# A one-core transformer layer: beginning and passage to the experts reordered, register loop unrolled

## The diff under test

At the beginning tile 0 is normalised wholly on VectorE, tile 1 is loaded into `x_res`, W_U is split in four column parts, and the fillers go from (10, 18, 16) to (3, 3, 1, 2, 5), the first two of them float32 matmuls of 256 columns. Later tiles of x are loaded from ScalarE's queue, and the slot table is filled from GpSimd's. All steps are written out. At the passage tiles 14 and 15 are both normalised on VectorE, tile 14 is placed and scattered ahead of the last normalisation, weight splits move behind it, and the expert rows are loaded ahead of five of expert 1's eight chunks.

```diff
-RESTS_FIRST = (10, 18, 16)
-RESTS = ((9, 2, 0, 0, 5, 6, 0), (4, 2, 18, 11, 5, 38, 7))
+RESTS_FIRST = (3, 3, 1, 2, 5)
+RESTS = ((9, 2, 0, 0, 4, 4, 0), (4, 2, 18, 6, 5, 38, 3))
...
         def each_step(eng, step):
-            for i in range(-1, 4):
-                step(i, i // 2, i % 2, True, True, i >= 0, i >= 1, i >= 2)
-            with eng.Fori(2, TILES // 2 - 1) as k:
-                for p in range(2):
-                    step(2 * k + p, k, p, True, True, True, True, True)
-            for i in range(TILES - 2, TILES + 2):
-                step(i, i // 2, i % 2, False, i < TILES - 1, i < TILES, i <= TILES, True)
+            for i in range(-1, TILES + 2):
+                step(i, i // 2, i % 2, i < TILES - 2, i < TILES - 1, 0 <= i < TILES, 1 <= i <= TILES, i >= 2)
...
# SyncE, beginning
             sp.dma_start(x_ahead[:], x[0:P, :]).then_inc(x_ahead_in, 16)
+            sp.dma_start(cst[:], consts).then_inc(consts_in, 16)
             load_proj(0)
-            sp.dma_start(cst[:], consts).then_inc(consts_in, 16)
+            sp.dma_start(x_res[:], x[P:2 * P, :]).then_inc(x_second_in, 16)
...
# SyncE, passage
-            for kk in range(4):
+            sp.wait_ge(att_done, TILES)
+            for kk in NATIVE:
                 load_chunk(1, kk, 1)
+            load_chunk(1, 0, 1)
             for n in range(2):
                 sp.wait_ge(scattered[n], 16 * (TILES // 2))
...
-            sp.wait_ge(att_done, TILES)
-            for kk in range(4, CHUNKS):
+            for kk in SPLIT[1:]:
                 load_chunk(1, kk, 1)
...
# TensorE, product with W_U
-                    if straight and i == -1:
-                        pe.wait_ge(proj_lo, 1)
                     for hc in range(C):
+                        if straight and i == -1:
+                            pe.wait_ge(wu_lo, 1 + hc)
...
# TensorE, start
+            for _ in range(RESTS_FIRST[0]):
+                pe.matmul(scores_ps[:, 0:2 * P], ident, cst[:, 0:2 * P], start=True, stop=True)
             pe.wait_ge(ln_hat[0], 1)
             transpose4(tr_b, hat).then_inc(p_tr, 1)
-            pe.wait_ge(p_hi, 1)
-            keep_clock(RESTS_FIRST[0])
+            for _ in range(RESTS_FIRST[1]):
+                pe.matmul(scores_ps[:, 0:2 * P], ident, cst[:, 0:2 * P], start=True, stop=True)
...
# ScalarE
+                if ahead2 and i >= 0 and i + 3 < TILES:
+
+                    act.wait_ge(ln_hat[0], i + 3)
+                    act.dma_start(x_ahead[:], x[(i + 3) * P:(i + 4) * P, :]).then_inc(x_ahead_in, 16)
...
+            def w_u_high(part):
+                n = slice(part * P, (part + 1) * P)
+                hi(W_U[:, 0, :, n], proj_raw[0][:, :, n], proj_in[0], 16, wu_hi, scale=WS)
...
# VectorE, step 17 (TILES + 1), then steps 16 and 17
                 if straight and i == TILES + 1:
-                    chunk_low(0, SPLIT[1])
+                    place(i - 3, q)
...
+                if back1:
+                    lo(flat(x2_t, 1), tr_b[:, :], flat(x2_t, 0), x2_hi, i, x2_lo)
+                if not straight or 3 <= i <= TILES:
+                    place(i - 3, q)
+                if straight and i >= TILES:
+
+                    dve.wait_ge(ln_mv[2], i - 1)
+                    rstd_guess(dve, 2, i - 2, row[:, p, D:D + 2])
...
-                    chunk_low(0, SPLIT[0] if i == TILES else SPLIT[2])
+                if straight and i == TILES:
+
+                    chunk_low(0, SPLIT[0])
...
# GpSimd
+                if isinstance(i, int) and 1 <= i <= 2:
+
+                    pool.wait_ge(s_done, i + 1)
+                    for n in range(8 * (i - 1), 8 * i):
+                        pool.dma_start(slot_table[n * P:(n + 1) * P, :], fill).then_inc(filled, 16)
...
                 if isinstance(i, int) and i == TILES + 1:
+                    scatter_row(i - 3, *neighbour(k, p, -3))
```

More of the change, by code:

```diff
@@ L204, in program @@
         proj_in = [sem(f"proj_in{n}") for n in range(4)]
+        wg_in = sem("wg_in")
+        last_issued = sem("last_scatter_issued")
+        x_second_in = sem("x_of_second_tile_in")
+        wu_hi, wu_lo = sem("w_u_parts_hi"), sem("w_u_parts_lo")
         proj_hi = sem("proj_hi")
@@ L399, in load_proj @@
                 sp.dma_start(proj_raw[n], w.rearrange("(c p) d -> p c d", p=P)).then_inc(proj_in[n], 16)
-            def load_ahead(t):
-                sp.wait_ge(ln_hat[0], t)
-                sp.dma_start(x_ahead[:], x[bass.ds(t * P, P), :]).then_inc(x_ahead_in, 16)
             sp.dma_start(x_ahead[:], x[0:P, :]).then_inc(x_ahead_in, 16)
+            sp.dma_start(cst[:], consts).then_inc(consts_in, 16)
             load_proj(0)
-            sp.dma_start(cst[:], consts).then_inc(consts_in, 16)
+            sp.dma_start(x_res[:], x[P:2 * P, :]).then_inc(x_second_in, 16)
+            sp.dma_start(b_raw[:], b_col).then_inc(b_in, 16)
             load_ctx_t(0, 0)
-            sp.dma_start(b_raw[:], b_col).then_inc(b_in, 16)
-            sp.dma_start(wg_raw[:], wg.rearrange("(c p) e -> p c e", p=P)).then_inc(b_in, 16)
-            load_ahead(1)
+            sp.dma_start(wg_raw[:], wg.rearrange("(c p) e -> p c e", p=P)).then_inc(wg_in, 16)
+            sp.wait_ge(ln_hat[0], 1)
+            sp.dma_start(x_ahead[:], x[2 * P:3 * P, :]).then_inc(x_ahead_in, 16)
             def load_smalls():
@@ L427, in step @@
                 straight = isinstance(i, int)
-                if ahead2 and not (straight and i < 1):
-                    load_ahead(i + 2)
                 if cur:
                     after(sp, x1_done, i)
+                    if straight and i == 0:
+                        sp.wait_ge(ln_hat[0], 2)
                     sp.dma_start(x_res[:], x[bass.ds(i * P, P), :]).then_inc(x_res_in, 16)
@@ L443, in step @@
                     load_ctx(1, 1)
[L444 to L448, removed]
                 if straight and i == -1:
                     load_ctx_t(1, 1)
-                    load_ahead(2)
                 elif ahead2:
@@ L569, in step @@
                     rest(0)
+                if straight and i == 0:
+                    pe.wait_ge(ln_hat[0], 2)
+                    transpose4(tr_b, hat).then_inc(p_tr, 1)
                 if cur:
@@ L589, in step @@
                     if straight and i == -1:
-                        keep_clock(RESTS_FIRST[1])
+                        keep_clock(RESTS_FIRST[2])
                 if back2:
@@ L625, in step @@
                     if straight and i == 0:
-                        keep_clock(RESTS_FIRST[2])
+                        keep_clock(RESTS_FIRST[3])
                 if back1:
@@ L630, in step @@
                     if straight and i == 1:
-                        pe.wait_ge(proj_lo, 3)
+                        pe.wait_ge(proj_lo, 2)
                     project(q_ps, W_Q, range(C)).then_inc(q_done, 1)
@@ L635, in step @@
                     transpose4(tr_a, att).then_inc(att_tr, 1)
+                    if straight and i == 0:
+                        keep_clock(RESTS_FIRST[4])
                 if back1:
@@ L638, in step @@
                     if straight and i == 1:
-                        pe.wait_ge(proj_lo, 4)
+                        pe.wait_ge(proj_lo, 3)
                     project(k_ps, W_K, (0, 1))
@@ L657, in step @@
                     if straight and i == 0:
-                        pe.wait_ge(proj_lo, 2)
+                        pe.wait_ge(proj_lo, 1)
                 for c in range(C):
@@ L661, in step @@
                         mm = three(of_ps[:, :], both(att_t, c, A), both(W_O, c, A), c == 0, c == C - 1)
-                    if ahead2 and c == 0:
+                    if ahead2 and c == 0 and not (straight and i == -1):
                         pe.wait_ge(ln_hat[0], i + 3)
@@ L746, in normalise @@
             def normalise(n, t, source, moments):
-                act.wait_ge(ln_shift[n], t + 1)
+                act.wait_ge(ln_shift[n], t if n == 0 else t + 1)
                 act.activation(hat[:], source, ACT.Identity, bias=minus_mean[:, n:n + 1],
@@ L753, in step @@
                 straight = isinstance(i, int)
+                if straight and i == 1:
+                    proj_high(2)
                 if back2:
@@ L788, in step @@
                     act.wait_ge(x2_tr, min(i, TILES) if straight else i)
-                    if not (straight and i == TILES + 1):
+                    if not (straight and i >= TILES):
                         normalise(2, i - 2, row[:, p, 0:D], row[:, p, D:D + 2])
@@ L805, in step @@
                         act.wait_ge(x3_tr, i - 1)
-                    normalise(0, i + 2, x_ahead[:], mv[:, 0])
+                    normalise(0, i + 2, (x_res if straight and i == -1 else x_ahead)[:], mv[:, 0])
                 if back1:
                     hi(qk[:, 1, :], k_ps[:, :], k_done, i, k_cast, scale=1.0 / WS)
+                if ahead2 and i >= 0 and i + 3 < TILES:
+                    act.wait_ge(ln_hat[0], i + 3)
+                    act.dma_start(x_ahead[:], x[(i + 3) * P:(i + 4) * P, :]).then_inc(x_ahead_in, 16)
```

(68 more changed lines are left out.)

## The program it belongs to

```python
x = x + xattn(layernorm(x), ctx, W, b)      # ctx: 32 x 512 x 512
x = x + attn(layernorm(x), Wq, Wk, fc1, fc2)
x = x + ffn(layernorm(x), Wg, bg, W1, b1, W2, b2)

def xattn(p, q, W, b):
    s = p @ (q @ W.T + b).T                  # per batch
    return relu(softmax(s) @ q @ W.T + b)
def attn(h, Wq, Wk, ...):                    # rotary embedding on bf16 q, k; one head
    o = sum(where(causal, exp(q @ k.T / sqrt(512)), 0), -1)
    return relu(o @ fc1_w.T + fc1_b) @ fc2_w.T + fc2_b
def ffn(x, ...):                             # 16 experts, D 512, H 2048, 128 places each
    score = softmax(x @ Wg + bg); gate, idx = max(score), argmax(score)
    # a token beyond an expert's 128 places gives 0
    return gate * (relu(buf[idx] @ W1[idx] + b1[idx]) @ W2[idx] + b2[idx])
```

## Where the time went without the edit

| what | us |
|---|---|
| time, median of 3 runs (825.31 to 825.50) | 825.41 |
| the profiled execution's own time | 825.31 |
| its span | 823.6 |
| TensorE matmul busy | 788.4 (96%) |
| VectorE busy | 539.9 (66%) |
| ScalarE busy | 396.0 (48%) |
| GpSimd busy | 142.6 (17%) |

### Profiler output for the unedited kernel

How to read it: one execution, slowest core, us unless ns; L and a number is a source line. 1 busy time by engine, 2 the same in 40 slices (tenths; PEclk the granted TensorE clock), 3 DMA queues, 4 the chain that set the end, 5 groups by cost and what they waited for, 6 DMA issues and landing times.

```text
span 823.6 us, 20494 instructions
## 1 busy us (share of the span) xinstructions
PE 788.4 (96%) x7831; PEld 519.6 (63%) x7831; DVE 539.9 (66%) x1161; ACT 396.0 (48%) x647; POOL 142.6 (17%) x380
## 2 busy tenths in 40 slices
PE   5899999999999999999889999999999999999995
PEld 3456666666665666565437767667777766677763
DVE  2265666665566656656776777757788777777880
ACT  2343333333333333334426666656666766766670
POOL 2211123333222223311220000001101010011110
PEclk9999999999999999999999999999999999999999
DMA  9999665566555655555259999949999999999930
GB/s 349 386 352 378 251 252 212 203 235 247 217 211 193 242 218 191 228 216 235 72 193 337 375 384 384 366 169 365 349 379 374 369 389 360 389 350 366 388 131 13
DMA packets 46661, 232.99 MB, mean 283 GB/s; under 512 B 9030, under 2 KB 9158, under 8 KB 22035
## 3 DMA queue, kind: packets, MB, share of 16 engines
q1 hardware_dynamic: 42770, 223.36, 72.0%
q0 software_dynamic: 3840, 8.93, 2.8%
HBM read 219.12 MB, written 16.84 MB: 286 GB/s over the span
## 4 chain that ended last, share of the span: by engine, by line
PE 76%; POOL 7%; DVE 6%; issue 5%; ACT 2%; DMA 2%; POOLq 1%; DVEq 0%; SPq 0%; ACTq 0%
PE out_fc_ps L710 13%; PE scores_ps L539 7%; PE out_fc_ps L509 5%; PE out_fc_ps L511 5%; PE out_fc_ps L510 5%; PE q_routing_ps L509 4%; PE q_routing_ps L511 4%; PE q_routing_ps L510 4%; PE k_self_scores_ps L511 4%; PE k_self_scores_ps L510 4%; PE k_self_scores_ps L509 4%; PE u_att_ps L622 3%; PE out_fc_ps L607 2%; PE transposes_a_ps L518 2%; PE u_att_ps L509 2%
## 5 line engine op out<-in xcount | busy, mean ns | idle before, releaser
L880 DVE SCALAR_TENSOR_TENSOR ions_then_split_chunks<-raw_weights,ions_then_split_chunks 128x2048 f16<-128x2048 f32 x64 | 145.4, 2285 | 57.7 <-ACT ions_then_split_chunks L837 57.3
L837 ACT ACTIVATE ions_then_split_chunks<-raw_weights 128x2048 f16<-128x2048 f32 x64 | 120.3, 1934 | 0.0
L509 PE MATMUL q_routing_ps<-ctions_then_expert_tiles,ions_then_split_chunks 128*128 128x128 f16 x512 | 87.8, 220 | 0.0
L510 PE MATMUL q_routing_ps<-ctions_then_expert_tiles,ions_then_split_chunks 128*128 128x128 f16 x512 | 87.7, 219 | 0.0
L511 PE MATMUL q_routing_ps<-ctions_then_expert_tiles,ions_then_split_chunks 128*128 128x128 f16 x512 | 87.7, 219 | 0.0
L880 DVE SCALAR_TENSOR_TENSOR text_then_split_chunks<-ntext_then_raw_weights,text_then_split_chunks 128x2048 f16<-128x2048 f32 x32 | 72.8, 2288 | 7.1 <-ACT text_then_split_chunks L837 7.1
L1191 POOL DMA_INDIRECT out<-ctions_then_expert_tiles x16 | 27.9, 1746 | 280.4 <-DVE ctions_then_expert_tiles L1123 165.6
L856 ACT ACTIVATE ctions_then_expert_tiles<-q_routing_ps,ctions_then_expert_tiles 128x128 f32<-128x128 f32 x128 | 37.4, 398 | 76.2 <-PE q_routing_ps L511 76.2
L856 ACT ACTIVATE ctions_then_expert_tiles<-k_self_scores_ps,ctions_then_expert_tiles 128x128 f32<-128x128 f32 x128 | 36.9, 382 | 56.2 <-PE k_self_scores_ps L511 56.2
L837 ACT ACTIVATE text_then_split_chunks<-ntext_then_raw_weights 128x2048 f16<-128x2048 f32 x32 | 61.3, 1935 | 0.0
L710 PE MATMUL out_fc_ps<-ntext_then_raw_weights,ctions_then_expert_tiles 128*128 128x512 f32 x128 | 56.3, 592 | 0.0
(11 more groups left out here) (208 smaller groups left out, 2174.3 us busy)
## 6 DMA issues: line engine op xcount, KB each, us to landing
raw_weights<-w SPq DMA_DIRECT2D x64, 1024.0 KB, 7.1
ntext_then_raw_weights<-w SPq DMA_DIRECT2D x48, 1024.0 KB, 7.0
ntext_then_raw_weights<-ctx_tr SPq DMA_DIRECT2D x16, 1024.0 KB, 6.7
ntext_then_raw_weights<-ctx SPq DMA_DIRECT2D x16, 1024.0 KB, 6.8
text_then_split_chunks<-ctx_tr SPq DMA_DIRECT2D x16, 1024.0 KB, 6.7
text_then_split_chunks<-ctx SPq DMA_DIRECT2D x16, 1024.0 KB, 6.8
text_then_split_chunks<-w SPq DMA_DIRECT2D x16, 1024.0 KB, 10.0
slot_table<-rows_for_slots SPq DMA_DIRECT2D x16, 258.0 KB, 10.8
```

What stands on the lines that cost most here:

```text
L509: pe.matmul(out_ps, left[0], right[0], start=first, stop=False)
L510: pe.matmul(out_ps, left[0], right[1], start=False, stop=False)
L837: act.activation(w_split[kk][:, 0], raw[kk], ACT.Copy, scale=WS).then_inc(w_hi[kk], 1)
L880: dve.scalar_tensor_tensor(out=dst, in0=src, scalar=scale, in1=high, op0=ALU.mult, op1=ALU.subtract).then_inc(done, 1)
```

## Forecast, written ahead of the run

The prediction took chains of waits at the beginning and the passage, not matmul work, to bound the kernel. It summed 825.4 - 9 - 6 to about 810 us, between 803 and 817.

## Timing with the edit

Faster: a run takes 1.7% less time than it did.

The changed kernel takes 811.56 us (median of 4 runs, 808.05 to 814.17), the kernel before 825.36 us in the same runs. The ratio is 0.9833, with an interval of 0.9800 to 0.9865, so it is 13.8 us faster. The profiled execution is the slowest of the four, 814.17 us, with a span of 812.3 us.

| stage | begins before, us | begins after, us | gained in it, us |
|---|---|---|---|
| beginning, to the scores of tile 2 | 0 | 0 | 6.1 |
| scores of tile 2 to those of tile 15 | 65.98 | 59.91 | 3.6 |
| scores of tile 15 to the first expert product | 368.71 | 359.01 | 4.0 |
| experts, to the end | 436.60 | 422.94 | -2.4 |
| end | 823.6 | 812.3 | 11.3 |

A forecast was written before the change was run, and what follows sets the result against it.

The forecast's parts named there:

- I give the unrolled loop nothing: Middle steps: writing out the register loop's steps was given no gain in the sum.
- The beginning, some 10 us less 1: Start of kernel: earlier first product and fewer fillers gain some 10 us, less 1 us if the table fill delays rsqrt.
- the earlier first product: Beginning: tile 0 normalised on VectorE and W_U split in quarters let the first product start earlier, 5 us.
- the fillers left out: Beginning: 3.7 us for 17 fillers gone and about 2 us of the 16, as other waits lie beneath.
- The half clock through the first two steps: Beginning: with most fillers gone TensorE might fall to half clock, some 20 us more, about 830 us; slower 0.06.
- The table fill on GpSimd's queue: Beginning: the slot table's fill might delay GpSimd's rsqrt steps, costing 1 us.
- The passage, some 6 us: Passage to the experts: earlier last scatter, moved split, earlier normalisation of tile 14 and fewer fillers gain some 6 us.
- The scatter freed of its predecessor: Passage: tile 14's scatter starts about 6 us sooner, so the last goes once its slot is there, 2.5 us.
- the filler term: Passage: seven fillers (2.83 us) become three, of which about 1.3 us shows.
- The earlier slot: Passage: moved split frees the last transposed copy, about 1 us; earlier normalisation of tile 14 gives about 1.5 us.
- What is gained ahead of the experts should stay: Expert stage: TensorE is nearly always busy there, so gains made ahead of it should remain.

## Review

### Why the prediction was right in its sum and wrong in its terms

The forecast was 810 us, from 803 to 817, and 811.56 us was measured. Several terms were wrong, and their errors cancelled, so that the sum came so near is in part luck. Its own terms add up to 9.7 and 6.3 us, which it took as 9 and 6.

- **The main cause.** TensorE's path became shorter in three stages: by 6.1 us before the scores of tile 2, by 3.6 us in the middle steps and by 4.0 us at the passage; the experts gave 2.4 us back in the profiled execution (span 823.6 to 812.3 us), which is the slowest of the four. The largest single cause that was shown by itself is the register loop: with only the steps written out the kernel took 820.62 us against 825.34 us (4.0 us less by the ratio of the runs), and the stretch from tile 4 to tile 15 took 253.00 us instead of 256.65 us.
- **"I give the unrolled loop nothing": failed.** It was worth 3.65 us. The steps ahead of the loop in the kernel before showed it: tiles 3 and 4 begin their scores 23.04 us apart (89.02 and 112.06 us), while from tile 4 to tile 15 a step takes 256.65 / 11 = 23.33 us. In the loop GpSimd's twenty small rsqrt instructions of a step took 8.85 us instead of 6.53 us, since between each two of them its sequencer waits for a count worked out from the loop's register; so the next tile of x was normalised late, and TensorE lost 0.32 to 0.40 us to it in each of the ten steps. That is read from the traces; a loop without these waits was not run. The Trainium skill, "Runtime: NRT & Kernel Launch", Instruction fetch mechanics, says that a taken branch to code outside the fetched window costs a fetch from memory before work goes on. The trace does not show that as the cause here: the loop branches once in two steps, and both steps are longer, at the same place.
- **The beginning, some 10 us less 1: the mechanism was wrong, the size 6.1 us.** The sum gave 5 us to the earlier first product; it came 3.4 us sooner (11.40 instead of 14.80 us), and with that start alone the kernel took 825.39 us, ratio 1.0004. It gave 5.7 us to the fillers left out. With 31 of them put back into the changed kernel the scores of tile 2 stayed at 59.65 us (59.91 us without). Neither alone was what the steps waited for. In the kernel before tile 2 of x was loaded only after tile 1 had been normalised, at 19.8 us, and was itself normalised at 39.1 us, just before step 0 ended at about 40 us; and tile 3 of x, issued at 38 to 40 us on SyncE's queue in the kernels that keep it there, took 16 to 19 us behind the context. In the changed kernel tile 1 has a buffer of its own, tile 2 is issued at 6.94 us, and tile 3 on ScalarE's queue at 31.4 us lands in 7.4 us. The parts pay only together: with the steps written out, x on ScalarE's queue and W_Q split later the scores of tile 2 came at 63.55 us, with the new start added at 64.52 us (with a stretch at half clock, 1.2 GHz, from 39.1 us on, which the other did not have), and only with tile 1's buffer too at about 59.7 us. The last figure is that of the changed kernel with 31 fillers put back: up to the scores of tile 2 it differs from the one at 64.52 us only in this buffer with the order of loads that follows from it, in where tile 1 is transposed, in five more fillers and in the queue of the table fill, which showed no effect. So some 4.9 us of the 6.1 us go with the buffer, given the other parts; the buffer without them was not tried.
- **What then bounds the beginning.** With the fillers gone TensorE waits 3.1 us for the context pair of tile 1 and, after that wait, runs the product in 5.35 us, in part at half clock, instead of 3.68 us; with 31 fillers put back it began the product 0.9 us later and ran it in 3.65 us at full clock, so for tile 2 the two came out even. The half clock through the first two steps, which the prediction named as the way to a slower kernel, did not come: up to the scores of tile 2 the granted clock is 0.97 in both kernels. The table fill on GpSimd's queue, to which the sum gave 1 us, showed no effect beyond the spread of runs.
- **The passage, some 6 us: 4.0 us.** The scatter freed of its predecessor was right: the last one waits 0.8 us after its slot instead of 3.3 us, as forecast 2.5 us. So was the filler term: from the rows' normalisation to the first product it takes 2.67 us instead of 4.09 us, 1.4 us for the forecast 1.3 us. The earlier slot fell short: counted from the scores of tile 15 it comes 1.2 us sooner, where the sum had 2.5 us for the moved split and the normalisation. The clock took the rest: in the profiled execution it is at half from 388.1 to 391.5 us, after a wait of 1.7 us; in the changed kernel with the table fill back on SyncE's queue, whose passage kept the full clock after the same wait, the slot comes 2.8 us sooner. Missing was what was put in instead: VectorE holds its splits until the last scatter is issued, and the rows, landed at 417.8 us, wait for it until 420.27 us. Without that hold the kernel took 809.74 us, and the way from slot to first product was 1.3 us shorter.
- **"What is gained ahead of the experts should stay": failed by 2.4 us in the profiled execution.** The granted clock of the first 24 us of the experts fell from 0.99 to 0.94, about 1 us: a stretch at half clock, 422.2 to 425.6 us, falls on products, where in the kernel before (433.8 to 437.2 us) it fell mostly on fillers. After the last output scatter was issued the end took 8.5 us (803.77 to 812.3) instead of 7.2 us (816.36 to 823.6); it is not always so, as with the table fill back on SyncE's queue it took 7.2 us. Over the four executions the time goes with the granted clock: 814.17 us at a mean of 0.989, 811.98 at 0.992, 811.13 at 0.993 and 808.05 at 0.997.

### What to carry to other kernels

Where several chains end within two microseconds of each other, leaving one out gives nothing; follow the chain of waits on to the next one before giving a term its price, above all through small loads that share a queue with large ones and through buffers that let only one tile be under way. Compare the length of a step in a register loop with that of the same step written out: both stood in the trace of the kernel before; then look for the one place in the step where the time goes, here a chain of small instructions that each wait. Where one engine is held back for another's sake, ask what is queued behind the hold.

### What the runs showed of the hardware

- In a register loop, GpSimd's twenty dependent instructions of 128 x 1 elements took 8.85 us, as each waits for a count worked out from the loop's register; written out, with the counts fixed, they took 6.53 us.
- A load of 256 KB took 16.8 us on SyncE's queue behind 1 MB loads, and 7.4 us on ScalarE's queue at a like point of the changed kernel; in the two kernels that kept the old order of the other loads it took 8.6 and 10.1 us. The Trainium skill, "DMA: Bandwidth & Descriptors", Queues, rings and completion order, says that each transfer engine goes round the queues that have work for it; that agrees with a small load passing a long queue, though the bandwidth is shared.
- GpSimd's indirect scatter into the slot table took 0.98 to 1.06 us while VectorE did small work, and 1.18 to 2.82 us when it began while VectorE split weights, an operation with two inputs in SBUF. In all 14 such scatters of the traces it ended 0.87 to 0.88 us after the split that was running at its start, also where the next split had begun by then, so it went as if held for the rest of the first. From issue to landing it took 7.0 and 4.6 us beside splits at the passage of the kernel before, and 2.5, 2.5 and 3.2 us without them in the changed kernel. But one without any split, at 372.50 us of the changed kernel, took 9.04 us to land, so the landing has other causes too. The Trainium skill, "SBUF — State Buffer", Who interferes with whom, says that a VectorE instruction with two SBUF inputs contends with a GpSimd instruction that reads SBUF; these scatters agree.
- With 31 fillers put back where TensorE waits anyway neither the scores of tile 2 nor the first expert product came later, and the median was still 2.7 us higher, with a granted clock of 0.88 in the first 24 us of the experts: at half from 421.7 to 428.5 us, in the changed kernel from 422.2 to 425.6 us. Why it stayed there longer was not found.
